# Split-weight loads issued from ScalarE's queue instead of SyncE's, in a fused cross-attention and feed-forward kernel

## The chip, the cores and the metric

The kernel runs on one core of one Trainium2 chip. A core has TensorE (PE) for matrix products, VectorE (DVE), ScalarE (ACT) and GpSimd (POOL) for work on tiles, and SyncE (SP), which here only issues transfers. All engines run their own instruction streams in order and wait for each other through semaphores. Transfers between the on-chip memory (SBUF) and the device memory run on 16 DMA engines, which are shared by all queues; SP has one queue (q1 in the profile) and ACT another (q10). The metric is the time of one execution on the device, in microseconds (us); lower is better.

## The reference

Four sequences of 512 tokens and width 512. One cross-attention block with 16 heads of 128, whose context is cut into 257 "image" keys and 255 "text" keys with separate weights, and one feed-forward block with ternary weights and 8-bit activations:

```python
q = rms_norm(x @ q_w + q_b, nq_s).reshape(B, S, H, D)
k_txt = rms_norm(txt_ctx @ k_w + k_b, nkt_s).reshape(B, -1, H, D)
v_txt = (txt_ctx @ v_w + v_b).reshape(B, -1, H, D)
out_txt = sdpa(q, k_txt, v_txt)
...
out_img = sdpa(q, k_img, v_img)
out = (out_txt + out_img).reshape(B, S, INNER)
return out @ o_w + o_b
...
x = x + _L0_xattn_ref(_layernorm(x, axis=-1), ctx_2048, ...)
x = x + _L0_ffn_ref(_layernorm(x, axis=-1), L0_ffn_w1, L0_ffn_w2, L0_ffn_w3)
```

## The kernel before

To keep float32 accuracy with 16-bit products, each operand is split into a high and a low half of float16, and each product is three matmuls (`triple`, lines 1941 to 1943). The split weights are made once, during the first sequence, and stored in device memory as `w_split`: six matrices (WQ, WK, WKI, WV, WVI, WO) of four chunks, each chunk 1 MB (128 partitions, two halves a, four blocks of 512 columns). In SBUF there is room for four chunks, `ws[:, 0..3]`; they are loaded again for every sequence, in a fixed order (`LOADS`, `PLACE`).

For each of the four sequences b the program has a head (`head(b)`: the q and k projections) and a core (`core(b)`: scores, softmax, values, output projection); after the fourth core comes the feed-forward block. The word core stands below for this stage of the program, of which there are four, the first to the fourth; the chip's core is one.

A core is written as 76 slots by hand. In slot s every engine does its part of the unit u (one head and one quarter of the rows; 64 units) that lies a fixed number of slots back:

- PE multiplies the scores of unit s (line 1941 to 1943, `psum<-kt,qt`), then, from slot 12 on and in two slots of four, the probabilities times the values of the head of 12 slots ago (`psum<-pt,vt`), and then halves of "jobs": 16 value tiles (`psum<-ws,xc`) and 16 output tiles (`psum<-ws,qt`), placed by `HALF_SLOTS` and, for the first three and the last four, around the slots.
- DVE takes the row maxima of unit s-1 (line 1755), the reciprocals of the sums of unit s-2 (line 1764), the low half of the probabilities of unit s-4 (line 1771, `ring<-ring,srp`), and reads the job tiles (lines 1680, 1688, 1725) and the head outputs (line 1789).
- POOL negates the maxima of unit s-1 (line 914), scales the reciprocals (line 920) and makes the text part of the probabilities (line 924).
- ACT makes the exponentials of unit s-1 (line 1168, two of them, each followed by a read of the accumulated sum; they need POOL's negated maxima), the image part of the probabilities of unit s-2 (line 1177; it needs POOL's scaled reciprocals), the high half of the value tiles that ended in the slot (`v_high`, line 1143), one row of values for the last image key (`row_high`, line 1150, from the row that SP loads at line 731), and the high half of a head's output (line 1191).
- SP turns the probabilities of every unit with a transposing transfer (`pt<-ring`, line 792, 128 x 1024 values of 16 bits) once DVE's low half is there; there are two places for the turned probabilities of a head, so the first transpose of a head also waits for the values product of the head two before it.

Between its transposes SP loads the weights of the core. Function `weights(b, u)` runs ahead of the transpose of unit u: WV and WVI chunk 2 whole at u = 0 (line 603), chunk 3 of both in halves at u = 5 to 8, WO chunks 0 and 1 at u = 12 to 15, WO 2 and 3 at u = 28 to 31 and, except in the last core, chunk 0 of the next WQ at u = 44 and 45 (line 608 for the halves). Before each group it waits until PE has used what stands in the place (`s_v`, `s_op`). These are 16 transfers in each of the first three cores and 14 in the last.

```python
HALF_SLOTS = [1, 1] + list(range(1, 9)) + [9, 9, 10, 10, 11, 11, 14, 15] + \
    [18, 19, 22, 23, 26, 27, 30, 31] + [34, 35, 38, 39, 42, 43, 46, 47] + \
    [50, 51, 54, 55, 58, 59, 62, 63] + list(range(64, 70)) + [74, 74]
```

The buffers of exponentials and of probabilities are rings of 6: ACT and POOL write the probabilities of unit n only when the transpose of unit n-6 has landed (`s_pt`).

Of the kernel before, what the change touches and what calls it, by code (L numbers as in the profile page):

```python
# [25 lines left out]
NB, S, D = 4, 512, 512  # L26
# [4 lines left out]
NK = D // P  # L31
# [17 lines left out]
WQ, WK, WKI, WV, WVI, WO = range(6)  # L49
# [5 lines left out]
def build(nc, x, ctx_in, q_w, q_b, k_w, k_b, v_w, v_b, ki_w, ki_b, vi_w, vi_b, o_w, o_b,  # L55
          nq_s, nkt_s, nki_s, w1, w2, w3, out):
    ctx = ExitStack()
    with ctx:
# [507 lines left out]
        def _(sp):  # L566
# [33 lines left out]
            def load(w, c):  # L600

                j, _ = PLACE[w, c]
                sp.dma_start(ws[:, j], w_split[w, c].rearrange("p a (k n) -> p a k n", k=NK)).then_inc(s_wl[j], 16)
# [134 lines left out]
            def weights(b, u):  # L738

                if u == 0:  # L740
                    if b == 0:
                        for t in (0, 1):
                            sp.wait_ge(s_wst[t], 16 * [e[2] for e in SPLITS].count(t))
                    sp.wait_ge(s_v, 16 * b + 4)
                    load(WV, 2)
                    load(WVI, 2)
                if u == 5:
                    if b == 0:
                        for t in (2, 3):
                            sp.wait_ge(s_wst[t], 16 * [e[2] for e in SPLITS].count(t))  # L750
                    sp.wait_ge(s_v, 16 * b + 8)
                if u == 12:
                    sp.wait_ge(s_v, 16 * b + 12)
                if u == 28:
                    sp.wait_ge(s_v, 16 * b + 16)
                for u0, w0, c0, w1, c1 in ((5, WV, 3, WVI, 3), (12, WO, 0, WO, 1), (28, WO, 2, WO, 3)):
                    if u0 <= u < u0 + 2:
                        load_half(w0, c0, u - u0)
                    if u0 + 2 <= u < u0 + 4:
                        load_half(w1, c1, u - u0 - 2)  # L760
                if b < NB - 1:
                    if u == 44:
                        sp.wait_ge(s_op, 16 * b + 4)
                    if 44 <= u < 46:
                        load_half(WQ, 0, u - 44)

            def core(b):

                for u in range(NU):
                    n = NU * b + u  # L770
                    weights(b, u)
# [187 lines left out]
        def _(act):  # L959
# [192 lines left out]

            def core(b):
# [8 lines left out]
                for s in range(N_SLOTS):  # L1162
# [16 lines left out]
                    for job in ended_in(s):  # L1179
                        if job[0] == "v":  # L1180
                            v_high(b, job[1], job[2])
                    for c in range(NC):
                        if row_slot(b, c) == s:
                            row_high(b, c)
# [1079 lines left out]
```

## Time and profile before

| | us |
|---|---|
| three runs | 1244.09, 1244.68, 1247.98 |
| median | 1244.68 |
| the profiled execution: its own time | 1244.37 |
| its span from first to last instruction | 1242.5 |
| PE busy in the span | 1177.9 (95%) |
| DVE busy | 1079.8 (87%) |
| ACT busy | 883.9 (71%) |
| POOL busy | 465.9 (37%) |
| DMA queue q1 (SP), share of 16 engines | 80.3% |
| DMA queue q10 (ACT) | 0.0% |

The cores lie at about 164 to 334, 435 to 600, 695 to 860 and 954 to 1115 us. The profile gives for each engine its busy time, for each idle stretch of an engine the instruction or transfer that ended it, and for each transfer its issue (the time the issuing engine's instruction stream spends on it) and its landing. Busy PE is not PE at its peak: matmuls overlap, a matmul of 512 columns is shown with 0.38 us but the next starts 0.22 us after it. Issuing a transfer is not counted as busy time of an engine.

### The profile page before, as it was taken

To read this page: it belongs to the slowest core of one execution; us is meant where nothing else is said; L and a number is where in the kernel's file an instruction comes from. 1 tells how busy PE (TensorE), PEld (TensorE's weight loads), DVE (VectorE), ACT (ScalarE), POOL (GpSimd) and SP (SyncE) were. 2 spreads that over 40 slices of the span, in tenths; PEclk is the share of its full clock that TensorE was granted. 3 is DMA by queue.
4 is the path that set the end of the run, shared out by engine and by line. 5 is a ranking of instruction groups with operands and counts; after the bars stand their busy time and mean duration, and the time that the engine had idled before them with its cause. 6 is when DMAs were issued, how large, how long until landed. Compare 5 with 4: busy or idle time off the path is not lost.

```text
span 1242.5 us, 21297 instructions
## 1 busy us (share of the span) xinstructions
PE 1177.9 (95%) x6279; PEld 610.0 (49%) x6279; DVE 1079.8 (87%) x3041; ACT 883.9 (71%) x2009; POOL 465.9 (37%) x963
## 2 busy tenths in 40 slices
PE   4997789999999999999999999999999999999998
PEld 2475444434447744444458544444486443444443
DVE  6899879999978699999867799999596999978885
ACT  6989837877377678775487578773865887746774
POOL 1323214555234245553143255550341555542330
PEclk9998899999999999999999999999999999999999
DMA  9958947998795869997959599979875899796454
GB/s 347 397 206 308 368 179 174 183 225 162 174 303 166 286 172 213 194 194 153 288 170 296 164 215 187 212 149 231 261 206 214 211 193 199 153 266 158 104 114 98
DMA packets 404828, 263.82 MB, mean 212 GB/s; under 512 B 348229, under 2 KB 365253, under 8 KB 393450
## 3 DMA queue, kind: packets, MB, share of 16 engines
q1 hardware_dynamic: 404416, 262.36, 80.3%
q8 instruction: 51, 0.84, 0.3%
q14 instruction: 63, 0.52, 0.1%
q10 hardware_dynamic: 298, 0.11, 0.0%
HBM read 138.91 MB, written 36.86 MB: 141 GB/s over the span
## 4 chain that ended last, share of the span: by engine, by line
PE 49%; DVE 16%; issue 12%; ACT 6%; POOL 3%; DMA 1%; SPq 0%; DVEq 0%; ACTq 0%
PE psum L1941 13%; PE psum L1943 13%; PE psum L1942 13%; DVE ring L1771 6%; PE psum L2213 5%; ACT ring L1168 5%; POOL snmax L914 3%; DVE ring L1755 3%; PE psum L2223 3%; DVE xres L1725 1%; DVE smax L1755 1%; DVE vt L1688 1%; DVE qt L1789 1%; DVE kt L1307 0%; PE psum L2063 0%
## 5 line engine op out<-in xcount | busy, mean ns | idle before, releaser
L1168 ACT ACTIVATE ring<-ring,snmax 128x257 f32<-128x257 f32 (+1 forms) x512 | 254.7, 500 | 121.6 <-POOL snmax L914 121.3
L1941 PE MATMUL psum<-xc,ws 128*128 128x255 f16 (+2 forms) x768 | 239.5, 312 | 13.9 <-DVE ws L1387 7.2
L1942 PE MATMUL psum<-xc,ws 128*128 128x255 f16 (+2 forms) x768 | 239.5, 312 | 0.0
L1943 PE MATMUL psum<-xc,ws 128*128 128x255 f16 (+2 forms) x768 | 239.4, 312 | 0.0
L1755 DVE CUSTOM_DVE_ANT_0 ring<-psum,rob,rq 128x257 f32<-128x257 f32 (+1 forms) x512 | 224.9, 477 | 2.7 <-PE psum L1943 2.7
L1771 DVE SCALAR_TENSOR_TENSOR ring<-ring,srp 128x257 f16<-128x257 f32 (+1 forms) x512 | 222.7, 479 | 0.3 <-ACT ring L1177 0.3
L914 POOL TENSOR_SCALAR snmax<-smax 128x2 f32<-128x2 f32 x256 | 85.5, 334 | 270.4 <-DVE smax L1755 270.4
L924 POOL TENSOR_SCALAR ring<-ring,srec 128x255 f16<-128x255 f32 x256 | 141.4, 552 | 24.3
L1177 ACT ACTIVATE ring<-ring,srp 128x257 f16<-128x257 f32 x256 | 127.8, 499 | 1.5 <-POOL srp L920 1.5
L875 POOL CAST kt<-ring 128x512 f16<-128x512 f32 x64 | 70.4, 1109 | 118.1 <-ACT ring L1041 118.1
L1941 PE MATMUL psum<-pt,vt 128*128 128x512 f16 x256 | 97.0, 379 | 9.2 <-DMA pt<-ring 8.1
L1941 PEld LDWEIGHTS psum<-xc,ws 128*128 128x128 f16 x768 | 76.5, 100 | 55.0 <-DVE ws L1387 11.8
L1941 PE MATMUL psum<-kt,qt 128*128 128x512 f16 x256 | 97.5, 381 | 5.8 <-DVE smax L1755 4.6
L1941 PE MATMUL psum<-ws,qt 128*128 128x512 f16 x256 | 97.0, 379 | 3.3 <-DVE qt L1789 3.3
L1941 PE MATMUL psum<-ws,xc 128*128 128x512 f16 x256 | 97.0, 379 | 0.0
L1942 PE MATMUL psum<-kt,qt 128*128 128x512 f16 x256 | 97.0, 379 | 0.0
L1943 PE MATMUL psum<-kt,qt 128*128 128x512 f16 x256 | 97.0, 379 | 0.0
L1943 PE MATMUL psum<-ws,xc 128*128 128x512 f16 x256 | 97.0, 379 | 0.0
L1943 PE MATMUL psum<-ws,qt 128*128 128x512 f16 x256 | 97.0, 379 | 0.0
L1942 PE MATMUL psum<-ws,qt 128*128 128x512 f16 x256 | 97.0, 379 | 0.0
L1942 PE MATMUL psum<-ws,xc 128*128 128x512 f16 x256 | 97.0, 379 | 0.0
L1943 PE MATMUL psum<-pt,vt 128*128 128x512 f16 x256 | 97.0, 379 | 0.0
(285 smaller groups left out, 2415.1 us busy)
## 6 DMA issues: line engine op xcount, KB each, us to landing
ws<-w_split SPq DMA_DIRECT2D x50, 1024.0 KB, 6.8
ws<-w_split SPq DMA_DIRECT2D x60, 512.0 KB, 5.1
w_split<-ws SPq DMA_DIRECT2D x16, 1024.0 KB, 5.1
vt<-in_L_ffn_w_dram SPq DMA_DIRECT2D x8, 704.0 KB, 7.7
w_split<-pt SPq DMA_DIRECT2D x5, 1024.0 KB, 8.5
ffn_t<-vt SPq DMA_DIRECT2D x3, 1408.0 KB, 10.0
qt<-in_L_xattn_q_w_dram SPq DMA_DIRECT2D x8, 512.0 KB, 10.2
vt<-in_ctx_dram SPq DMA_DIRECT2D x4, 1024.0 KB, 5.2
```

The costliest lines, as they stand in the source:

```text
L875: pool.tensor_copy((qt, kt)[ph][:, 0, j, :], bufa[:, j % 4, :]).then_inc(s_qkh, 1)
L914: pool.tensor_scalar(snmax[:, n % 8, :], smax[:, n % 8, :], -1.0, None, ALU.mult)\
L924: pool.tensor_scalar(probs(n)[:, N_IMG:S], exps(n)[:, N_IMG:S], srec[:, n % 8, 1:2], SP_, ALU.mult, ALU.mult).then_inc(s_pht, 1)
L1168: e = act.activation(exps(n)[:, c0:c1], exps(n)[:, c0:c1], ACT.Exp, bias=snmax[:, n % 8, k:k + 1], accum_out=ssum[:, n % 8, k:k + 1])
L1177: act.activation(probs(n)[:, 0:N_IMG], exps(n)[:, 0:N_IMG], ACT.Copy, scale=srp[:, n % 8, 0:1]).then_inc(s_phi, 1)
L1755: ins = dve.tensor_tensor_reduce(out=exps(n)[:, c0:c1], in0=bank[n % 3][:, c0:c1], in1=rkb[:, c0:c1], scale=rq[:, 2, u % NT:u % NT + 1], s ...
L1771: ins = dve.scalar_tensor_tensor(out=probs(n)[:, S + c0:S + c1], in0=exps(n)[:, c0:c1], scalar=srp[:, n % 8, k:k + 1], in1=probs(n)[:, c0:c1],
L1941: pe.matmul(dst, lh, rh, start=first, stop=False)
L1942: pe.matmul(dst, lh, rl, start=False, stop=False)
L1943: return pe.matmul(dst, ll, rh, start=False, stop=last)
L2213: mm = pe.matmul(dst[:, 0:n], f_xqt[:, t % 4, k * P:(k + 1) * P], w[:, k * F + c0:k * F + c0 + n], start=(k == 0), stop=(k == NK - 1))
L2223: mm = pe.matmul(down_bank(t), f_hqt[t % 2][:, k * P:(k + 1) * P], w2t[:, k * D:(k + 1) * D], start=(k == 0), stop=(k == NF - 1))
```

## The change

The function `weights` moves from SP's program to ACT's. In ACT's core it is called in every slot s, behind the slot's `v_high` and ahead of `row_high`. It issues the same transfers, of the same sizes, into the same places, on the same semaphores: WV and WVI chunk 2 in slots 2 and 3, the halves of chunk 3 in slots 9 to 12, WO 0 and 1 in slots 16 to 19, WO 2 and 3 in slots 32 to 35, and the next WQ's chunk 0 in slots 49 and 50. Its waits (`s_v`, `s_op`, in the first core also `s_wst`) go with it. SP keeps its transposes, the rows of line 731, the raw inputs and all loads of the heads.

```diff
             def core(b):
                 for u in range(NU):
                     n = NU * b + u
-                    weights(b, u)
                     if b == 0 and u == 1:
                         load_row(0, 0)
...
+            def weights(b, s):
+
+                if s == 2:
+                    if b == 0:
+                        for t in (0, 1):
+                            act.wait_ge(s_wst[t], 16 * [e[2] for e in SPLITS].count(t))
+                    act.wait_ge(s_v, 16 * b + 4)
+                    act.dma_start(ws[:, 0], w_split[WV, 2].rearrange("p a (k n) -> p a k n", k=NK))\
+                       .then_inc(s_wl[0], 16)
+                if s == 3:
+                    act.dma_start(ws[:, 1], w_split[WVI, 2].rearrange("p a (k n) -> p a k n", k=NK))\
+                       .then_inc(s_wl[1], 16)
+                if s == 9:
+                    if b == 0:
+                        for t in (2, 3):
+                            act.wait_ge(s_wst[t], 16 * [e[2] for e in SPLITS].count(t))
+                    act.wait_ge(s_v, 16 * b + 8)
+                if s == 16:
+                    act.wait_ge(s_v, 16 * b + 12)
+                if s == 32:
+                    act.wait_ge(s_v, 16 * b + 16)
+                for s0, w0, c0, w1, c1 in ((9, WV, 3, WVI, 3), (16, WO, 0, WO, 1), (32, WO, 2, WO, 3)):
+                    if s0 <= s < s0 + 2:
+                        load_half(w0, c0, s - s0)
+                    if s0 + 2 <= s < s0 + 4:
+                        load_half(w1, c1, s - s0 - 2)
+                if b < NB - 1:
+                    if s == 49:
+                        act.wait_ge(s_op, 16 * b + 4)
+                    if 49 <= s < 51:
+                        load_half(WQ, 0, s - 49)
...
                         if job[0] == "v":
                             v_high(b, job[1], job[2])
+                    weights(b, s)
                     for c in range(NC):
                         if row_slot(b, c) == s:
                             row_high(b, c)
```

The new `load_half` of ACT is SP's with `act` in place of `sp`.

## Rows read from the trace of the kernel before

**Rows 1.** Waits of PE in the whole run: total us, times, longest.

```profile
PE psum L1941 <- DMA pt<-ring: 8.1, 7, 2.1
PE psum L1941 <- DVE smax L1755: 4.6, 21, 0.8
```

**Rows 2.** Stretch, length, busy us of PE, PEld, DVE, ACT, POOL; four stretches' sum.

```profile
990.00:1090.00 100.00, 96.15 (x441) 42.09 (x439) 99.12 (x358) 78.49 (x254) 54.63 (x141) 1.00 0.91 181
sum 400.00, PE 385.84 PEld 166.62 DVE 396.18 ACT 315.00 POOL 218.00; mean PE 96.46 PEld 41.65 DVE 99.05 ACT 78.75 POOL 54.50
```

**Rows 3.** Score matmuls of the third core: duration, first and last start.

```profile
L1941 PE MATMUL psum<-kt,qt x64: 379/379/390, 695.1 to 829.4; 128*128 128x512 f16 x64
```

**Rows 4.** The same of the fourth core.

```profile
L1941 PE MATMUL psum<-kt,qt x64: 379/379/390, 954.3 to 1088.6; 128*128 128x512 f16 x64
```

**Rows 5.** Waits of PE from 730 to 830 us, third core.

```profile
PE psum L1941 <- DMA pt<-ring: 0.4, 1, 0.4
```

**Rows 6.** Waits of PE from 990 to 1090 us, fourth core.

```profile
PE psum L1941 <- DMA pt<-ring: 3.2, 2, 2.1
```

**Rows 7.** Transfer issues by line: duration ns min/median/max, first and last start.

```profile
L608 SPq DMA_DIRECT2D ws<-w_split x60: 439/577/1295, 195.7 to 1035.4; - x60
L792 SPq DMA_TRANSPOSE pt<-ring x256: 1231/1238/3519, 182.7 to 1100.0; - x128
```

**Rows 8.** SP's issues in order of time, second core: start, duration.

```profile
440.91 0.80 SPq L603 DMA_DIRECT2D ws<-w_split  x2
...
481.09 2.79 SPq L792 DMA_TRANSPOSE pt<-ring  x1
483.93 0.57 SPq L608 DMA_DIRECT2D ws<-w_split  x1
```

**Rows 9.** PE in order of time: first value tile of chunk 2; first product of the fourth head.

```profile
456.25 0.38 PE L1941 MATMUL psum<-ws,xc 128*128 128x512 f16 x1
...
490.66 0.38 PE L1941 MATMUL psum<-pt,vt 128*128 128x512 f16 x1 [1.22 <-DMA pt<-ring]
```

**Rows 10.** ACT in order of time, second core, slots 2, 17 and 18.

```profile
444.15 0.69 ACT L1143 ACTIVATE vt<-psum,svs 128x512 f16<-128x512 f32 x1
...
477.46 0.51 ACT L1168 ACTIVATE ring<-ring,snmax 128x257 f32<-128x257 f32 x1 [0.81 <-POOL snmax L914]
...
478.36 0.19 ACT L1168 ACTIVATION_READ_ACCUMULATOR ring<-ring,snmax 128x1 f32 x1
478.46 0.50 ACT L1177 ACTIVATE ring<-ring,srp 128x257 f16<-128x257 f32 x1
...
479.43 0.50 ACT L1168 ACTIVATE ring<-ring,snmax 128x257 f32<-128x257 f32 x1
...
480.31 0.19 ACT L1168 ACTIVATION_READ_ACCUMULATOR ring<-ring,snmax 128x1 f32 x1
```

**Rows 11.** DVE in order of time: the reciprocals of these two units.

```profile
478.58 0.17 DVE L1764 RECIPROCAL srec<-ssum 128x2 f32<-128x2 f32 x1
...
481.03 0.15 DVE L1764 RECIPROCAL srec<-ssum 128x2 f32<-128x2 f32 x1
```

**Rows 12.** POOL in order of time, the scaled reciprocals of slot 17.

```profile
477.50 0.29 POOL L920 TENSOR_SCALAR srp<-srec 128x2 f32<-128x2 f32 x1
```

**Rows 13.** ACT's own transfer issues: one beside SP's, one alone.

```profile
4.23 0.83 ACTq L961 DMA_DIRECT2D ring<-in_L_xattn_nki_s_dram  x1
...
187.45 0.25 ACTq L1136 DMA_DIRECT2D v_last<-acc_q  x1
```

**Rows 14.** Waits of DVE from 201 to 206 us, first core.

```profile
DVE vt L1688 <- ACT vt L1150: 1.4, 1, 1.4
```

**Rows 15.** ACT's row for the last image key, first core.

```profile
203.71 0.72 ACT L1150 ACTIVATE vt<-acc_q,gsc 1x512 f16<-1x512 f32 x1 [1.44 <-DMA acc_q<-v_last]
```

**Rows 16.** Transfers by tile: queue, operation, times, KB each, us from issue to landing.

```profile
ws<-w_split SPq DMA_DIRECT2D x50, 1024.0 KB, 6.8
ws<-w_split SPq DMA_DIRECT2D x60, 512.0 KB, 5.1
```

More of the change, by code:

```diff
@@ L736, in row @@
                     load_row(b, c)
[L738 to L765, printed above, removed]
             def core(b):
@@ L1151, in row_high, with load_half @@
                                scale=gsc[0:1, 3:4]).then_inc(s_rhi, 1)
+            def load_half(w, c, a):
+                j, _ = PLACE[w, c]
+                act.dma_start(ws[:, j, a], w_split[w, c][:, a, :].rearrange("p (k n) -> p k n", k=NK))\
+                   .then_inc(s_wl[j], 16)
+            def weights(b, s):
[28 more added lines that the diff above has]
+                        load_half(WQ, 0, s - 49)
             def core(b):
```

## The prediction

> **What bounds the kernel now.** I read the page first. It tempts: PE is busy for 95% of the span, and the longest wait that PE has inside the cores is for turned probabilities, 8.1 us in 7 waits [rows 1]. These are the transposes that SP issues, and between them SP issues the loads that the change takes away. The order of SP's issues shows how it comes to that: four half loads stand among the transposes of the fourth head, one transpose there needs 2.79 us to issue where the median is 1.24, and PE starts the values product of that head 1.22 us late [rows 7 to 9].
>
> So the question is who sets the pace of a core, and for that I cut it into stretches. In 206 to 306, 470 to 570, 730 to 830 and 990 to 1090 us, one stretch in each core, DVE is busy for 396.2 of 400 us, PE for 385.8 [rows 2]. DVE has no gap left there to speak of; PE has, and its other waits are mostly for DVE's maxima [rows 1]. Two cores settle it. In the stretch of the third core PE waits 0.4 us for turned probabilities, in that of the fourth 3.2 us [rows 5, 6]. From the first to the last score product the third core takes 829.4 - 695.1 = 134.3 us [rows 3], the fourth 1088.6 - 954.3 = 134.3 us [rows 4]. A PE that was held 2.8 us longer came out at the same time, since DVE worked on through the stall at what PE had put ahead of it. A wait of PE for a transpose is thus worth nothing while DVE is full.
>
> DVE in turn hangs on ACT by a hair. In slot 17 ACT ends the exponentials with the read of the sum at 478.36 + 0.19 = 478.55 us [rows 10], and DVE's reciprocal starts at 478.58 [rows 11]: 0.03 us. In the next unit it is 480.31 + 0.19 = 480.50 against 481.03, or 0.53 us. The two alternate through the core. Where the margin is 0.03, ACT itself has waited 0.81 us for POOL before these exponentials; where it is 0.53, it has not waited. So ACT has about half a microsecond to spare in every slot, and whatever it is delayed beyond that, DVE loses.
>
> **The change, part by part.**
>
> Removed from SP: 3 x 16 + 14 = 62 issues, 8 of whole chunks at 0.80 / 2 = 0.40 us [rows 8] and 54 of halves at 0.58 [rows 7], 34.5 us in all. SP computes nothing, and nobody waits for it but through what it transfers. The transposes behind the loads issue earlier, the fourth head's by up to four loads, 2.3 us, and the 1.22 us of PE should go there. At the eighth head (slots 32 to 35) the loads come no earlier than before and have to pass the same DMA engines, which are 91% busy there [rows 2]; part of the wait stays. I expect PE's waits for turned probabilities to fall from 8.1 us to between 2 and 4. By the argument above that is worth 0; its bounds are 0 and all 8.1.
>
> One wait of DVE itself is tied to SP's queue. In the first core ACT's row for the last image key waits 1.44 us for a row that SP loads behind two half loads and a transpose [rows 15], and DVE waits 1.4 us for ACT [rows 14]. With the loads off this queue the row goes out behind the transpose alone; it has to land 1.4 us earlier, and 512 KB less ahead of it are worth 6.8 - 5.1 = 1.7 us, by what a whole chunk takes longer to land than a half [rows 16]. I take the whole 1.4 us; its bounds are 0 and 1.4.
>
> Added to ACT: the same 62 issues. The trace has no load of this size on ACT's queue; by SP's price it is 0.58 us of ACT's instruction stream [rows 7]. It is not more work than there is room for: in a stretch of 100 us ACT is idle for 21 [rows 2], and the ten loads in it cost 5.8. What counts is where in the slot it falls. It stands behind the image probabilities and `v_high` and ahead of the next exponentials. In even slots the next exponentials wait for POOL anyway, 0.81 us: covered, even if the load begins only when ACT's last operation ends. In odd slots there are 0.53 us: if the load begins that late, 0.05 us is lost in each of the 31 loads in odd slots, 1.5 us together. If ACT's instruction stream runs ahead of its operations, the load can begin when POOL's scaled reciprocals are there, at 477.50 + 0.29 = 477.79 us [rows 12], and is over at 478.37, before the operation ahead of it has even begun (478.46). ACT's operations do start before the ones ahead of them have ended (478.46 against 478.55 [rows 10]), so the stream runs ahead; I take 0, with 1.5 as the other end. The cover is gone when an issue lasts longer than this; that is the rival below.
>
> The added waits: each group's `s_v` or `s_op` stands on ACT, and behind it the next exponentials, for which DVE waits. But the value tiles named by `s_v` are those that `v_high` has already waited for in the slot before or in this one, and the output tiles of `s_op` end in slot 47, two slots ahead. Cost 0.
>
> Loads that come later: WV and WVI chunk 2 were issued at 440.91 us; now they follow `v_high` of slot 2, which starts at 444.15 [rows 10], and the second follows one slot later, by 447 us. A whole chunk lands 6.8 us after its issue [rows 16], so by 453.8; PE needs it at 456.25 [rows 9]. Margin 2.4 us, cost 0; if the load took half as long again, PE would wait 1 us there, at a place where DVE is not yet full, four times. The other loads keep two slots or more.
>
> Sum against the profiled execution's own time: 1244.4 - 1.4 + 0 = 1243.0 us. Its time lies 0.3 us under the median of the runs, so 1243.3 us is the forecast for a median.
>
> **The rivals.**
>
> A. PE sets the pace after all. Then its 8.1 us come back, with the row's 1.4: 1244.7 - 9.5 = 1235.2 us. For it speaks PE's 95%; against it the two cores of equal length [rows 3, 4].
>
> B. Slower: ACT's load has to wait until SP's transpose has been issued, because both take turns at one generator. Where the two issued side by side, at the start of the kernel, one of ACT's issues took 0.83 us, where a later one, alone, took 0.25 [rows 13]; the transfers differ, so this is a hint and no proof. In an odd slot there are 479.43 - 477.79 = 1.64 us up to the next exponentials, and 0.53 of margin behind them: 2.17, of which the load itself takes 0.58. So a wait of up to 1.59 us costs nothing, and a transpose's usual 1.24 us is hidden. It decides from there: transposes beside loads last up to 2.79 us, the longest 3.52 [rows 7, 8]. A load that comes at a random point of a 2.79 us issue waits longer than 1.59 in 43% of cases, by 0.6 us on the mean: 0.26 us. For 31 loads that is 8 us, 1252.7; for all 62 at the longest issue, 62 x 1.93 = 120 us, which the median of 1.24 excludes.
> The Trainium skill, in Perfetto Trace Analysis, section DMA Instruction - HWDGE, says that the generator is locked for exclusive use from the lock until all descriptors of a transfer are made, and that the time shown for an issue includes the wait for the lock. By that rule the ACT issues would be shown longer than SP's 0.58 us, and the time would be that of this rival where the transposes are stuck; no row of this trace shows an ACT load beside a transpose.
>
> C. The loads are as much in the way as before, since the 16 engines are the same. Then PE's 8.1 us stay and the row still comes late: 1244.7 us, no change.
>
> **How the numbers follow.** Forecast 0.50, C 0.20, B 0.19, A 0.11. From no change a measurement of this kernel can tell about 0.3%, 3.7 us. The forecast (1243.3) and C (1244.7) lie within it, B outside on the slow side, A on the fast side, with a little of the forecast's edge: faster 0.12, same 0.69, slower 0.19. The forecast's own range is 1243.3, the row not won (+1.4), odd slots paid (+1.5): 1243 to 1246.5. The range for 8 in 10 leaves out most of A and the upper half of B: 1240 to 1251.5.
>
> **What would show it.** Right: PE's waits for turned probabilities fall by half or more, and its waits for DVE's maxima grow; DVE is as busy as before in the four stretches; from first to last score the second to fourth cores still take 134 to 135 us; DVE's 1.4 us in the first core are gone; ACT's loads are issued in about 0.6 us. Wrong: DVE shows new waits for ACT's exponentials or ACT's loads last over 2 us (B); DVE's busy share rises and the cores shorten by 2 us or more (A); PE's waits stay (C).

## The result, and the profile after

The changed kernel is slower: 1272.7 us (median of 4 runs, 1267.5 to 1279.4) against 1244.9 (4 runs, 1244.1 to 1248.0) for the kernel before on the same chip, a ratio of 1.022 with a 95% interval of 1.017 to 1.027. That it is slower is clear; whether the loss reaches 2% is not. Here and below, a run over 1.5% above the fastest of its kernel is left out of medians and ratios (one run, of the changed kernel with a ring of eight). The prediction said 1243.3, 1240 to 1251.5. The profiled execution is the longest of the four: own time 1279.4 us, span 1277.6, where the profile of before has a span of 1242.5. The profile thus has 35.1 us to account for, the medians 28.

In the kernel after, SP's transposes stand at L762 (L792 before), the half loads on ACT at L1126 (L608 on SP before), PE's first product of a triple at L1950 (L1941). First the waits over the whole run (total us, times, longest), the answers to [rows 1]:

```profile
PE psum L1950 <- DMA pt<-ring: 39.7, 8, 8.6
PE psum L1950 <- DVE smax L1764: 1.6, 10, 0.2
```

The wait that was to shrink from 8.1 us has grown to 39.7. There are 8 such waits, 7 before, but the longest is 8.6 us where it was 2.1. And ACT and POOL have waits that the profile of before does not list at all:

```profile
ACT ring L1185 <- DMA pt<-ring: 34.3, 16, 5.9
POOL ring L894 <- DMA pt<-ring: 51.8, 20, 6.8
```

L1185 writes the image part of the probabilities into one of six ring buffers, L894 the text part. Both have to wait until the transpose of the unit six back has read that buffer, and this now happens.

The stretches that answer to [rows 2] (columns: stretch, length, then busy us of PE, PEld, DVE, ACT and POOL, granted clock, DMA share, GB/s; the four are 208 to 308, 484 to 584, 750 to 850 and 1016 to 1116 us):

```profile
1016.00:1116.00 100.00, 90.72 (x408) 39.28 (x406) 91.55 (x328) 73.18 (x235) 49.62 (x130) 0.97 0.96 173
sum 400.00, PE 358.36 PEld 156.40 DVE 362.69 ACT 290.44 POOL 196.57; mean PE 89.59 PEld 39.10 DVE 90.67 ACT 72.61 POOL 49.14
```

DVE, full before with 396.2 of 400 us, is now idle for 37 of them. Its busy time over the whole run is 1080.3 us, against 1079.8 before: it does the same work with holes in it. The score products of the third and fourth core, the answers to [rows 3, 4]:

```profile
L1950 PE MATMUL psum<-kt,qt x64: 379/379/631, 716.7 to 857.0; 128*128 128x512 f16 x64
L1950 PE MATMUL psum<-kt,qt x64: 379/379/634, 981.8 to 1123.8; 128*128 128x512 f16 x64
```

From first to last that is 140.3 and 142.0 us where it was 134.3 both times. The first and second core grew from 146.4 to 160.4 and from 134.8 to 141.8. The four sum to 34.7 us, so all but 0.4 of the span's 35.1 us lie inside the cores.

The issues, the answer to [rows 7] (ns shortest/median/longest; the line below each is the time from issue to landing in us):

```profile
L1126 ACTq DMA_DIRECT2D ws<-w_split x54: 326/326/344, 199.7 to 1070.5; - x54
...
DMA to landing us min/median/max: 3.9/5.2/14.8
```
```profile
L762 SPq DMA_TRANSPOSE pt<-ring x256: 1231/1310/7582, 184.0 to 1135.2; - x128
...
DMA to landing us min/median/max: 3.0/3.4/16.8
```

ACT's issues are short and even, 0.33 us. SP is stuck for up to 7.6 us in one transpose. The median transpose lands nearly as before, after 3.4 us (3.3); the last ones land after up to 16.8, where the longest of before took 7.2. So a few transposes are very late.

The ten latest are all of the fourth head, from all four cores; its transposes land after 7.6 to 16.8 us. The first core, which grew most, has more: PE stands there for 2.1, 8.6 and 4.5 us, ahead of the values products of the second, fourth and eighth head. For the second core, the four transposes of that head and the four loads of WO chunks 0 and 1 beside them. Before:

```profile
L792 SPq DMA_TRANSPOSE pt<-ring x4: 1238/1266/2793, 477.2 to 484.9; - x4
...
DMA to landing us min/median/max: 4.6/5.6/6.0
```
```profile
L608 SPq DMA_DIRECT2D ws<-w_split x4: 572/578/645, 475.8 to 483.9; - x4
...
DMA to landing us min/median/max: 4.3/5.4/5.7
```

And after:

```profile
L762 SPq DMA_TRANSPOSE pt<-ring x4: 1452/2862/4312, 491.8 to 499.9; - x4
...
DMA to landing us min/median/max: 7.9/11.9/15.8
```
```profile
L1126 ACTq DMA_DIRECT2D ws<-w_split x4: 326/330/336, 489.2 to 496.7; - x4
...
DMA to landing us min/median/max: 4.4/8.2/14.1
```

The loads come in the same order among the transposes, 0.3 to 2.3 us earlier relative to them; they are late themselves. From the first load's issue to the landing of the head's last transpose it is 475.8 to 490.3 = 14.5 us before, and 489.2 to 511.6 = 22.4 us after, with the same eight transfers. What the DMA engines did in the two stretches (columns as above):

```profile
475.00:491.00 16.00, 14.78 (x69) 6.56 (x68) 15.87 (x57) 12.88 (x42) 8.20 (x22) 1.00 1.10 244
```
```profile
489.00:513.00 24.00, 16.09 (x73) 7.10 (x72) 17.05 (x61) 14.27 (x45) 8.15 (x23) 0.91 1.17 176
...
501.00:511.00 10.00, 3.08 (x15) 1.18 (x12) 4.99 (x20) 2.99 (x11) 1.08 (x5) 0.87 1.24 107
```

The first fence is before, the second after. The DMA share goes up, from 1.10 to 1.17 and 1.24, while the bytes per second fall from 244 to 107. The share adds up the time that packets were under way, so packets that stand about raise it; only GB/s tells what was moved. A load is cut into 16 parts, one for each engine, and each part reports its end to the load's semaphore. For the fourth load these reports came from 503.9 to 510.8 us. In every core one of the four loads has its parts' ends 4.4 to 6.9 us apart; before, no load there has them more than 1.2 us apart. The engines had fallen out of step, and neither a load nor a transpose counts as landed before its last part.

What it did to the others, in the waits from 489 to 514 us of PE, ACT and DVE:

```profile
PE psum L1950 <- DMA pt<-ring: 7.9, 1, 7.9
```
```profile
ACT ring L1185 <- DMA pt<-ring: 7.5, 3, 3.8
```
```profile
DVE qt L1798 <- ACT qt L1200: 3.9, 1, 3.9
DVE srec L1773 <- ACT ring L1176: 2.9, 1, 2.9
```

PE stands for 7.9 us ahead of the fourth head's values product, ACT for 7.5 at the ring (POOL for 10.7), and DVE for 6.8 behind ACT. This core is 7.0 us longer than before.

### The profile page after: what moved, and what is told of

It is laid out like the page before. It is cut to its first block, busy times and chain, and to the rows that moved or that the text cites. A ratio compares the mean times of both kernels' runs of the same rounds, so it can differ in the third digit from the quotient of the medians.

```text
span 1277.6 us, 21296 instructions
## 1 busy us (share of the span) xinstructions
PE 1183.0 (93%) x6279; PEld 613.0 (48%) x6279; DVE 1080.3 (85%) x3041; ACT 886.1 (69%) x2009; POOL 463.7 (36%) x963
## 4 chain that ended last, share of the span: by engine, by line
PE 54%; DVE 11%; issue 8%; DMA 8%; ACT 4%; POOL 2%; ACTq 0%; DVEq 0%; SPq 0%
PE psum L1950 15%; PE psum L1951 15%; PE psum L1952 15%; DMA pt<-ring 8%; PE psum L2222 5%; DVE ring L1780 4%; ACT ring L1176 3%; PE psum L2232 3%; POOL snmax L884 2%; DVE ring L1764 2%; DVE xres L1734 1%; DVE smax L1764 1%; DVE kt L1316 0%; DVE qt L1798 0%; PE psum L2072 0%
## 5 line engine op out<-in xcount | busy, mean ns | idle before, releaser
L1950 PE MATMUL psum<-xc,ws 128*128 128x255 f16 (+2 forms) x768 | 239.0, 311 | 13.2 <-DVE ws L1396 5.6
L894 POOL TENSOR_SCALAR ring<-ring,srec 128x255 f16<-128x255 f32 x256 | 140.5, 549 | 74.3 <-DMA pt<-ring 51.8
L1185 ACT ACTIVATE ring<-ring,srp 128x257 f16<-128x257 f32 x256 | 127.9, 500 | 35.7 <-DMA pt<-ring 34.3
L1950 PE MATMUL psum<-pt,vt 128*128 128x512 f16 x256 | 99.5, 389 | 40.3 <-DMA pt<-ring 39.7
L1950 PEld LDWEIGHTS psum<-xc,ws 128*128 128x128 f16 x768 | 76.3, 99 | 54.3 <-DVE ws L1396 10.2
L1950 PE MATMUL psum<-kt,qt 128*128 128x512 f16 x256 | 98.5, 385 | 2.3 <-DVE smax L1764 1.6
L1950 PE MATMUL psum<-ws,qt 128*128 128x512 f16 x256 | 97.0, 379 | 3.5 <-DVE qt L1798 3.5
L1951 PE MATMUL psum<-pt,vt 128*128 128x512 f16 x256 | 99.8, 390 | 0.0
L1952 PE MATMUL psum<-pt,vt 128*128 128x512 f16 x256 | 99.5, 389 | 0.0
L1951 PE MATMUL psum<-kt,qt 128*128 128x512 f16 x256 | 98.2, 384 | 0.0
L1952 PE MATMUL psum<-kt,qt 128*128 128x512 f16 x256 | 97.8, 382 | 0.0
L1950 PE MATMUL psum<-ws,xc 128*128 128x512 f16 x256 | 97.0, 379 | 0.0
L1951 PE MATMUL psum<-ws,xc 128*128 128x512 f16 x256 | 97.0, 379 | 0.0
## 6 DMA issues: line engine op xcount, KB each, us to landing
ws<-w_split ACTq DMA_DIRECT2D x54, 512.0 KB, 5.2
qt<-in_L_xattn_q_w_dram SPq DMA_DIRECT2D x8, 512.0 KB, 10.4
```

The lines of the kernel that those rows point to most:

```text
L894: pool.tensor_scalar(probs(n)[:, N_IMG:S], exps(n)[:, N_IMG:S], srec[:, n % 8, 1:2], SP_, ALU.mult, ALU.mult).then_inc(s_pht, 1)
L1185: act.activation(probs(n)[:, 0:N_IMG], exps(n)[:, 0:N_IMG], ACT.Copy, scale=srp[:, n % 8, 0:1]).then_inc(s_phi, 1)
L1950: pe.matmul(dst, lh, rh, start=first, stop=False)
L1951: pe.matmul(dst, lh, rl, start=False, stop=False)
L1952: return pe.matmul(dst, ll, rh, start=False, stop=last)
```

## The experiments

All ratios are to the kernel before, run on the same chip in the same job, with 95% intervals.

**Which loads.** The first takes the four loads of WO chunks 0 and 1 back to SP and leaves the other 46 on ACT; the second is the reverse, before with these 16 (four a core) on ACT in their slots of after. The lines that the first adds to SP:

```diff
+                    if u == 12:
+                        sp.wait_ge(s_v, 16 * b + 12)
+                    if 12 <= u < 14:
+                        load_half(WO, 0, u - 12)
+                    if 14 <= u < 16:
+                        load_half(WO, 1, u - 14)
```

> The changed kernel with WO chunks 0 and 1 back on SP's queue (u = 12 to 15); the other 46 loads stay on ACT. In the changed kernel PE stood 6 to 9 us at the fourth head of each core, just where these four halves and a run of queued transposes are in flight together. Theory S: most of the loss goes, 1246 to 1256 us. Theory A (ACT loses time by issuing): 46 of 62 issues stay, so three quarters of the loss stays, about 1265 us.

Measured: 1245.9 us, ratio 1.0010 (0.9994 to 1.0026). Forty-six loads on ACT's queue cost nothing that can be measured. The longest transpose there still took 12.8 us to land, in the first core beside WV chunk 3, and PE's waits were 9.9 us.

> The kernel before with WO chunks 0 and 1 alone moved to ACT (slots 16 to 19), 16 loads. Theory S: most of the loss is here, 1262 to 1272 us, with a PE wait for turned probabilities of 6 to 9 us at the fourth head of each core. Theory A: a quarter of the loss, about 1252 us. Theory P: slots 16 to 19 are within 1 us of SP's moments for these loads, so about 1245 us.

Measured: 1258.3 us, ratio 1.0120 (1.0093 to 1.0146), so +13 us. The waits of PE and ACT:

```profile
PE psum L1955 <- DMA pt<-ring: 19.5, 8, 6.1
...
ACT ring L1190 <- DMA pt<-ring: 10.8, 5, 3.0
```

PE's stalls at the fourth head are 3.0, 4.0 and 6.1 us in the second to fourth core, and these cores are 2.3, 3.0 and 6.1 us longer than before, 11.4 of the 13.1 us by which the span is longer. The first core shows a stall of 1.6 us there, about that of before (1.5): the first three transposes of that head are issued there 1.8 to 2.0 us apart, land within 7.4 us, and the parts of each load end within 0.9 us of each other. In the other cores they are issued 1.3 to 1.5 us apart and land after up to 14.6, and the parts of the third load end 2.6 to 5.3 us apart. So these four loads are the cause; but +1 and +13 do not add up to +28. By core, in one profile of each, after lost 14.0, 7.0, 6.0 and 7.7 us and this kernel 1.3, 2.3, 3.0 and 6.1: the larger part of the difference lies in the first core.

**ACT's issuing.** Before, and 62 issues by ACT in the places of the loads, each storing one row of 512 bytes.

```diff
+                    act.dma_start(small[n_small[0]:n_small[0] + 1, 0:P], ident[0:1, :]).then_inc(s_small, 16)
```

> The kernel before, loads on SP as they were, and in the 62 places where the changed kernel issues a load from ACT a store of one row of 512 bytes to a scratch tensor, from ACT. Theory A: slower as the changed kernel is, about 1272 us. Theories S and P: ACT's issues cost nothing, 1244 to 1247 us.

Measured: 1244.2 us, ratio 0.9995 (0.9986 to 1.0005). These issues, 0.22 us each where those of the loads take 0.33, cost nothing.

**The transfers alone.** A kernel with nothing but 16 transposes of 128 x 1024 and 16 loads of 512 KB, one arrangement after the other. Of this and the other kernels of transfers alone there is one execution each.

> Only transfers, in eight phases that wait for each other; nothing of the reference is computed (the output is zeros). 16 transposes of 256 KB from SP, 16 loads of 512 KB from ACT, alone and together. Theory S (a transposing stream and loads of another queue, in flight together, get less out of the 16 engines than the same transfers in one queue): transposes alone some 16 x 1.24 = 20 us, loads alone some 16 x 1.4 = 22 us, alternating in one queue some 42 us, and from two queues clearly more, 55 us or above; two queues of plain transfers add up as one queue does. Theory P (only the moment of each load counts, not its queue): two queues take no longer than one queue, about 42 us.

Measured, as stretches (length, busy us of DVE and POOL, clock, DMA share, GB/s): transposes alone, loads alone, both by turns in SP's queue, both in two queues.

```profile
71.28:95.13 23.85, 0.00 (x0) 0.00 (x0) 1.00 0.93 176
95.23:118.47 23.24, 0.00 (x0) 0.00 (x0) 1.00 0.92 361
118.53:162.54 44.01, 0.00 (x0) 0.00 (x0) 1.00 1.08 286
162.55:207.72 45.17, 0.00 (x0) 0.00 (x0) 1.00 1.02 279
```

When both queues are full from the start, two queues lose nothing to speak of: 45.2 us against 44.0. But the loads take the front place. They were all done after 28.4 us, and in that time only 3758 of the 16384 transpose packets (256 bytes) had moved, 1.8 for each load packet of 4096 bytes; a transpose took up to 22.7 us to land. The same loads in rows of 1 KB shared more evenly (loads done after 41 of 44.3 us), and plain copies in rows of 256 bytes fared like the transposes. So it is not the transposing. The 16 loads by themselves, half of them in each queue, took 22.9 us (23.2 in one). This shows how a second queue can hold transposes up, but not the lost throughput of the kernel.

**The transfers at the kernel's pace.** Twelve transposes and four loads, let go at the fourth head's times (in ticks of a clock of VectorE copies); in one queue in the order of before.

```python
T_AT = [0.0, 1.4, 2.9, 4.7, 7.5, 9.0, 10.5, 13.8, 16.0, 19.0, 20.4, 21.8]
L_AT = [5.0, 8.5, 9.9, 12.7]
```

> Transfers only, nothing else computed: 12 transposes of 128 x 1024 and 4 loads of 512 KB, let go at the times at which a core's third and fourth head need them (a clock of small VectorE copies stands in for the rest), three times over: all in one queue in the order of before; loads on ScalarE's queue; the same in 1 KB rows; and both again with plain 256 B row copies in place of the transposes. In the kernel this stretch took 14.5 us from the first load's issue to the landing of the fourth head's last transpose in before, 22.4 us in after, with the same bytes. Theory 'order' (the engines' work is conserved and a second queue only changes who goes first): two queues within 1 us of one queue to the last landing of the fourth head's transposes, about 15 us in both, since all four loads are asked for ahead of its last transpose anyway. Theory 'throughput' (loads let go one by one beside queued transposes keep some engines waiting for others): one queue 14 to 15 us, two queues 18 to 23 us, and 1 KB rows nearer to one queue. If the plain row copies show the loss as well, it has nothing to do with transposes; if nothing shows it, it needs the rest of the kernel.

Measured from the first load's issue to the landing of the eighth transpose, three times each: one queue 13.5, 14.8 and 14.1 us, two queues 13.8, 14.3 and 14.2; in 1 KB rows 15.4 to 18.2; plain rows 14.0 to 14.2 in one queue, 14.3 to 14.5 in two. No loss. The clock ran a little slow, though, so the pattern was not quite that of after: the fifth to seventh transposes came 1.6 us apart, where after has 1.3 to 2.2. But the second core of after, with 1.65 and 1.50 us there, lost 7.0 us, so this spacing alone does not explain the difference.

**Other slots.** After, with the same four loads begun on ACT in slots 22 to 25.

```diff
-                for s0, w0, c0, w1, c1 in ((9, WV, 3, WVI, 3), (16, WO, 0, WO, 1), (32, WO, 2, WO, 3)):
+                for s0, w0, c0, w1, c1 in ((9, WV, 3, WVI, 3), (22, WO, 0, WO, 1), (32, WO, 2, WO, 3)):
```

> After, with the four loads of WO0 and WO1 begun in slots 22 to 25 on ScalarE in place of 16 to 19: then SP's queue holds the transposes of the sixth head, with no other load near them. If any load on the second queue beside transposes costs what WO0 and WO1 cost, it stays near after, 1265 to 1275, with PE's stall moved to the sixth head. If the loss needs the crowd of slots 9 to 19 (eight halves within eleven slots while the fourth head's transposes are due without slack), 1244 to 1252. If lateness of the weights themselves is the cost, slower than after.

Measured: 1253.9 us, ratio 1.0079 (1.0059 to 1.0099), a little above the range of the second case and well below that of the first. The sixth head's transposes now land after up to 12.9 us, and PE's longest wait is 3.1 us. Two thirds of the loss are gone.

**Rows of 1 KB.** After, with each of these four loads issued as four, in rows a quarter as long.

```diff
+                    for k in range(NK):
+                        act.dma_start(ws[:, j, a, k], w_split[w, c][:, a, k * 512:(k + 1) * 512]).then_inc(s_wl[j], 16)
```

> After, with each of the four loads of WO0 and WO1 issued as four loads in rows of 1 KB in place of 4 KB (same queue, same slots, same bytes, 12 more issues by ScalarE a core). Theory of the turns (a queue's turn is a packet, so a 4 KB packet takes the engine for as long as many 256 B packets of a transpose): the transposes of the fourth head land after some 7 to 9 us in place of 12 to 16, PE's wait there falls from 8 to 1 to 4 us a core, 1248 to 1260. If the size of the packet does not matter, 1268 to 1278; if the added issues (some 1 us a load) cost, up to 5 us more.

Measured: 1255.2 us, ratio 1.0096 (1.0058 to 1.0133). The fourth head's transposes land after 4.3 to 11.6 us, PE's waits fall from 39.7 to 16.7. Same queue, same slots, same bytes, and by the medians some 60% of the loss is gone. Either the size of the load's packets counts, or that each load now goes out in four issues over 1.3 to 2.1 us; the run does not separate the two. The transfers alone, at their looser pace, did not show it; there 1 KB rows were the slower ones.

**The loads ahead of them.** After, with chunks 2 and 3 of WV and WVI back on SP, as before has them.

```diff
-                for s0, w0, c0, w1, c1 in ((9, WV, 3, WVI, 3), (16, WO, 0, WO, 1), (32, WO, 2, WO, 3)):
+                for s0, w0, c0, w1, c1 in ((16, WO, 0, WO, 1), (32, WO, 2, WO, 3)):
...
 # SP
+                if 5 <= u < 7:
+                    load_half(WV, 3, u - 5)
+                if 7 <= u < 9:
+                    load_half(WVI, 3, u - 7)
```

> After, with the loads of WV2, WVI2, WV3 and WVI3 back in SP's queue (units 0 and 5 to 8): ScalarE begins WO0 to WO3 and WQ0 alone. If only WO0 and WO1 matter and the loads ahead of them do not: as with WO0 and WO1 alone, 1256 to 1262. If the size of the loss at the fourth head depends on what went ahead on ScalarE's queue in slots 9 to 12, also 1256 to 1262, as this leaves those on SP; if it comes from WO2, WO3 or WQ0 being there as well, 1268 to 1278.

Measured: 1267.9 us (1257.5 to 1273.9), ratio 1.0169 (1.0110 to 1.0229). Its runs reach from those of the second experiment (1257.5 to 1264.6) to those of after. The loads ahead of WO are not needed for most of the loss. In its profile the cores lost 3.5, 8.3, 7.0 and 7.3 us: the second to fourth as much as in after, the first 3.5 in place of 14.0. But the loss varies from run to run by about as much as these kernels differ, and why +1 and +13 become +28 is not settled.

**The transfers at a closer pace.** The same twelve transposes and four loads.

```diff
-T_AT = [0.0, 1.4, 2.9, 4.7, 7.5, 9.0, 10.5, 13.8, 16.0, 19.0, 20.4, 21.8]
+T_AT = [0.0, 1.3, 2.7, 4.1, 7.8, 9.1, 10.5, 12.6, 15.6, 16.9, 18.6, 21.1]
```

> The paced transfers again, 12 transposes and 4 loads, now at the closer spacing that the fourth head has in after (1.3 to 1.4 us between transposes), and with what the earlier such run lacked: in some phases GpSimd, ScalarE and TensorE work on SBUF beside the transfers. In that earlier run one queue and two queues took the same 14 us, and the 16 parts of a load ended within 0.6 us of one another; in after the parts of the fourth load end 5 us apart (505.0 to 510.3) and the stretch takes 22 us. Theory 'spacing': the phase of two queues with idle engines already takes 17 to 22 us, its load parts ending over 2 us apart. Theory 'SBUF traffic': idle engines 13 to 15 us in both, and 17 to 22 us with the engines busy, in two queues alone. If one queue with busy engines is as slow as two, the queue is not what matters; if nothing shows the loss, it needs something else of the kernel, and stays open.

At the closer spacing, with nothing else running: one queue 13.6 and 14.2 us, two queues 18.6 and 18.8. The transposes of the first pair, one queue and then two (columns as above for issues):

```profile
L59 SPq DMA_TRANSPOSE pt<-probs x12: 1231/1337/2716, 36.4 to 57.0; - x12
DMA to landing us min/median/max: 3.2/3.9/6.1
...
L59 SPq DMA_TRANSPOSE pt<-probs x12: 1232/1337/5727, 60.7 to 85.5; - x12
DMA to landing us min/median/max: 3.1/4.2/12.0
```

This is the kernel's stretch in small: SP stuck for 5.7 us, transposes landing after 12.0 us, and the parts of the third load ending 4.3 and 5.2 us apart. This pattern of times and the two queues are enough to lose some 5 us; the rest of the kernel is not needed. With GpSimd working, the VectorE copies that are the clock ran at about a third of the pace over the first transposes, and the first load came 10 us ahead of the second. Two queues then took 24.9 and 28.6 us with GpSimd alone busy and 21.5 to 22.9 with ScalarE busy as well, one queue with all three engines busy 21.7 and 21.8. As these phases had another spacing, they say nothing on SBUF traffic.

> The paced transfers with idle engines at five time scales of the fourth head's pattern (the clock's copies are 224, 256, 288, 320 and 352 columns wide, so about 0.89, 1, 1.1, 1.2 and 1.3 times its spacing), one queue and two queues at each, twice. At scale 1 the earlier run gave 13.6 and 14.2 us in one queue, 18.6 and 18.8 us in two, from the first load to the landing of the eighth transpose. Theory 'crowd' (the second queue costs only when it puts more on the engines than they finish between two transposes): two queues lose 4 to 7 us at scales 0.89 and 1, 0 to 1 us from 1.2 on, as in the looser run. Rival 'always' (a load on a second queue costs transposes the same at any spacing): 4 to 5 us at every scale. Rival 'chance': loss and no loss mixed at one scale.

Measured as above in us, first and second time:

| scale | one queue | two queues |
|---|---|---|
| 0.89 | 13.7, 14.2 | 20.0, 21.8 |
| 1 | 14.2, 14.5 | 19.4, 18.6 |
| 1.1 | 15.2, 15.0 | 15.9, 15.3 |
| 1.2 | 15.0, 14.9 | 16.5, 17.1 |
| 1.3 | 15.5, 15.2 | 18.9, 19.4 |

The loss repeats itself at each scale, so it is not chance; but it falls to under 1 us at 1.1 and is back at some 4 us at 1.3. It is no simple matter of crowding: how the loads fall between the transposes counts too.

**The four loads spread.** After, with them on ACT in slots 16, 18, 20 and 22.

```diff
+                if s in (16, 18, 20, 22):
+                    load_half(WO, (s - 16) // 4, (s - 16) // 2 % 2)
```

> After, with the four loads of WO0 and WO1 on ScalarE's queue in slots 16, 18, 20 and 22 in place of 16 to 19: the same queue, bytes and count of issues, no two loads within 3.5 us (in after 0.7 to 3.5 us lay between them). Theory 'crowd': transposes of the fourth head land after 4 to 7 us in place of 12 to 16, PE's wait there falls from 8 to 0 to 3 us a core: 1244 to 1253. Rival 'always': each load on the second queue costs what it did, 1262 to 1275.

Measured: 1245.4 us, ratio 1.0008 (0.9998 to 1.0018). All 62 loads are on ACT's queue, those four begin two slots apart, 4.2 to 4.8 us in the second core (in after 1.4 to 3.5, not 0.7 to 3.5 as expected above), and the loss is gone. Spreading also means that two of the four are issued only behind the head's last transpose, in every core; the run does not separate this from the spacing. PE's and ACT's waits:

```profile
PE psum L1952 <- DMA pt<-ring: 7.8, 9, 2.4
...
ACT ring L1187 <- DMA pt<-ring: 1.4, 2, 1.2
```

**Other sets of loads.** The paced transfers at scale 1 once more.

```python
L_SETS = {"as_after": [5.0, 8.5, 9.9, 12.7], "no_third": [5.0, 8.5, 12.7], "close_pair": [8.5, 9.9], "alone": [8.5],
          "spread": [4.9, 8.2, 11.5, 14.8], "burst": [8.5, 8.5, 8.5, 8.5]}
```

> The paced transfers with idle engines at scale 1, twelve transposes each time at the same instants, and six sets of loads in one queue and in two: the four of after (5.0, 8.5, 9.9 and 12.7 us), those without the third, the close pair alone (8.5 and 9.9), one alone (8.5), four 3.3 us apart, and four at once (8.5). Measured by the landing of the eighth transpose and by how far apart the 16 parts of a load end. Theory 'close pair' (the loss comes where a second load follows within 1.5 us while transposes come as fast): the four of after and the close pair lose 3 to 5 us against one queue, the sets without the third, alone and spread 0 to 1 us; this is what the spread version of the kernel did. Rival 'load on the engines' (any time that the second queue holds as much): four at once lose at least as much as the four of after, the close pair less than half. Rival 'any': one alone loses 1 us or more.

Measured in us from the first transpose's issue, first and second time:

| loads | eighth transpose landed, one queue | two queues | all landed, one | two |
|---|---|---|---|---|
| four of after | 17.6, 19.1 | 24.5, 23.1 | 24.3, 25.2 | 29.1, 28.2 |
| without the third | 16.7, 16.5 | 18.0, 18.4 | 24.3, 24.3 | 24.3, 24.3 |
| close pair | 18.6, 18.8 | 17.6, 19.1 | 24.3, 24.3 | 24.3, 24.3 |
| one alone | 16.7, 16.4 | 15.8, 16.6 | 24.3, 24.4 | 24.3, 24.3 |
| four, 3.3 us apart | 18.6, 18.4 | 20.5, 18.8 | 25.1, 25.1 | 26.6, 24.4 |
| four at once | 21.3, 21.5 | 22.9, 22.4 | 26.6, 26.8 | 28.2, 27.7 |

(In one queue the fourth load of after stood behind the eighth transpose here.) "Close pair" fell: two loads 1.3 us apart lose nothing. "Load on the engines" holds in so far as two loads lose nothing and three lose 1.3 and 1.9 us, and fails in that four at once lose less (1.6 and 0.9) than the four of after (6.9 and 4.0, or 4.8 and 3.0 until all had landed). One load alone costs nothing. Four that are 3.3 us apart lost 1.9 us once and 0.4 the other time.

**Which wait passes it on.** After, with four score buffers and eight probability buffers in the ring; and the same in before.

```diff
-        RING = 6
+        EXPS, RING = 4, 8
-            return ring[:, n % RING, :]
+            return ring[:, n % EXPS, :]
-            return ring[:, RING + n % RING, :].bitcast(F16)
+            return ring[:, EXPS + n % RING, :].bitcast(F16)
-                        wait(dve, s_plo, n - RING + 1)
+                        wait(dve, s_plo, n - EXPS + 1)
```

> After, with the twelve ring buffers shared out as four for scores and eight for probabilities in place of six and six: ScalarE may then write the image probabilities of a unit when the transposes of the unit eight ahead of it, not six, have landed. In after ScalarE waited 34.3 us in 16 waits for such a buffer, PE 39.7 us for turned probabilities, and the cores lost 34.6 us. Theory 'ring' (VectorE goes idle because ScalarE stands at a buffer whose transpose is late): ScalarE's waits fall below 10 us and the time to 1246 to 1258. Theory 'PE' (VectorE goes idle because PE, stuck at the values product, brings no scores): PE's waits stay at 30 to 40 us and the time at 1264 to 1276. If both bind one after the other: between them, 1258 to 1266.

Measured: 1275.1 us (1261.2 to 1279.9), ratio 1.019 (1.0123 to 1.0257). The waits of ACT, PE and DVE:

```profile
ACT ring L1185 <- DMA pt<-ring: 5.2, 3, 2.7
...
PE psum L1950 <- DMA pt<-ring: 36.9, 10, 9.1
...
DVE ring L1764 <- PE psum L1952: 21.5, 10, 5.0
```

ACT hardly stands at the ring any more (POOL for 8.6 us in place of 51.8), and the time stays near that of after: DVE now waits 21.5 us for scores from PE, which in after were 3.5. "Ring" fell, "PE" holds.

> Before, with the same four and eight buffers: the control. Before shows no wait of ScalarE for a probability buffer, so 1242 to 1247, no difference; slower only if four score buffers are too few, which would show as waits of VectorE for its own low parts.

Measured: 1248.3 us, ratio 1.0034 (1.002 to 1.0047): the ring of eight costs 4 us by itself, and why is open. With these 4 us taken off, the kernel above still loses 1.6%, where after loses 2.2%. The intervals overlap, so a small gain cannot be excluded; "ring" would have needed far more.

## Why the prediction was wrong

**The bound.** Right for the kernel before: DVE sets the pace of the cores, and what is lost after is DVE's idle time in them. In the four stretches it is idle for 33.5 us more than before (13.2 us in the first, 5.9 to 7.6 in each of the others), and its busy time over the run is the same.

**The added issues on ACT.** Right: 0.33 us each, cheaper than SP's 0.58, and worth 0, as the run with the issues alone shows, and the one with the loads spread, where all 62 loads and their waits stand on ACT (1.0008). So the added waits cost nothing either.

**Rival B.** Its rule, the exclusive lock that the Trainium skill gives in Perfetto Trace Analysis, section DMA Instruction - HWDGE, would have stretched ACT's issues beside a stuck transpose. The trace does not agree: three half loads that ACT issued in the middle of transposes that held SP for 4.1, 4.2 and 5.6 us took 0.33 us each, and the longest of all 0.344. B had the sign of the result by another mechanism.

**The row of the last image key.** Right in itself: in the first core ACT's wait of 1.4 us for it is gone, and DVE's with it. Its 1.4 us are lost among the rest.

**The step that failed** is this one: "The transposes behind the loads issue earlier, the fourth head's by up to four loads, 2.3 us ... I expect PE's waits for turned probabilities to fall from 8.1 us to between 2 and 4. By the argument above that is worth 0; its bounds are 0 and all 8.1." It failed in its sign. It looked at SP's queue alone: a load that leaves this queue was taken for gone from the transposes' way, apart from its share of the engines. In SP's queue each load had its place between two transposes, which spaced the transposes, 2.0 to 3.8 us from issue to issue in the second core, and the parts of a load ended within 1.2 us of each other. On a second queue the first three transposes of the head follow each other by 1.3 to 2.2 us, with the loads beside them: the transposes get few of the bytes (1.8 small packets for a large one, in the transfers alone), the parts of a load end up to 6.9 us apart, and SP is stuck. That SP stands because of the slowest engine, and so keeps the others from work, is argued and not shown. The four transposes of the second core's fourth head landed after 7.9 to 15.8 us in place of 4.6 to 6.0, and PE's waits came to 39.7 us in place of 2 to 4.

The step also knew of one engine alone that waits for a transpose. In after ACT and POOL stand at the ring for 34.3 and 51.8 us besides.

The bounds for this wait left out that it might grow, though the working itself had rival C, in which the loads stay as much in the way as before. C missed too: they came to be more in the way.

**The argument that the step rests on** failed with it: "A wait of PE for a transpose is thus worth nothing while DVE is full." It was read from stalls of at most 2.1 us, and for short ones it is true: with the four loads spread, a stall of 2.4 us left the fourth core at 134.4 us. For long ones it is not. In after the second, third and fourth core have waits of 7.9, 7.6 (6.8 and 0.8) and 8.6 us, and these cores are 7.0, 6.0 and 7.7 us longer. With rows of 1 KB the second core has a single wait of 3.0 us and is 1.9 us longer. So the cost is not the wait less a fixed lead of PE: 2.4 us were free, and of 7.9 only 0.9 were. With the long waits come ACT's and POOL's at the ring and a lower granted clock of PE (last section); how much each of them costs, no run separates. In after the wait that DVE shows is one for ACT, which stands at the ring; with that ring widened it is one for PE's scores. Both come from the same late transposes. Taking the ring's away brought nothing that the runs can tell; PE's alone was not taken away.

**What stays open.** Why the engines fall out of step with one pattern of loads and not with another, a tenth slower or with a load fewer. The paced transfers show that it is so and that it repeats itself, not what decides it. Open too is why the first core of after lost 14.0 us, twice as much as the others.

The Trainium skill says in DMA: Bandwidth & Descriptors, section Rules for kernel authors, that spreading transfers over SP, ACT and GpSimd does not help bandwidth, as all run on the same 16 engines, and saves issue time alone. By that rule the time would have been that of C, no change. With the loads spread (1.0008) or without WO chunks 0 and 1 (1.0010) the runs agree; with four of them close beside four transposes the measurement is 1.022, and it decides.

## What to carry to other kernels

A load in the queue of what it competes with has a place among it; on a queue of its own it has none, and a stream of small packets that somebody waits for can be held up by far more than the load's own time: here transposes landed up to 16.8 us after their issue, beside loads that take 5.2. Before moving loads to another queue, look for the place where several come close together beside transfers due without slack, and try them further apart: here a distance of two slots made 2.2% into nothing. Which pattern costs has to be measured, as four loads at once lost less than the four of after. And a wait found harmless is harmless only at its length: here stalls of PE up to 2.4 us cost nothing, one of 3.0 cost 1.9, and one of 7.9 cost 7.0.

## What the runs showed of the hardware that was not expected

- With both queues full, the engines moved 1.8 packets of 256 bytes for each of 4096 bytes from the other queue: a ninth of its bytes. The Trainium skill, in DMA: Bandwidth & Descriptors, section Queues, rings and completion order, has each engine take turns between the queues it has work for, a whole packet at a time. This agrees in kind: the counts of the packets are within a factor of two of each other, the bytes are not.
- Two queues can lose throughput outright: in the transfers alone, at the closest spacings, 18.6 to 21.8 us in place of 13.6 to 14.5 for the same twelve transposes and four loads, with the parts of one load ending up to 5.8 us apart. With the same queues full from the start hardly anything is lost (45.2 against 44.0 us).
- The queue that issues transposes stands still when they pile up (one issue of 7.4 us in the paced transfers, 9.8 with the queues full, and 10.3 for plain copies in rows of 256 bytes). The other queue's issues of whole half loads stay at 0.33 to 0.37 us there, at up to 0.84 where four, and 1.9 where 16 are issued in a row.
- PE's waiting shows on its clock. In after PE stands from 503.9 to 512.0 us, and from 508.5 to 515.3 the granted clock is 0.50, the lower of its two levels (1.2 of 2.4 GHz); the first products after the stall took 0.58 to 0.63 us in place of 0.38. In the second core of before, from 480 to 520 us, PE is busy for 38.3 of 40 us and the granted clock is 1.00 throughout.
